# Ternary weights kept as signs with one late scale, a binarised weight written in one step, and new engine orders

## What was changed

- "prep 3" leaves each ternary weight as -1, 0 or 1: two VectorE passes over 128x1280 in place of four. Since relu(s h) squared is s squared times relu(h) squared for a positive s, the two scales come in as one factor, fc scale squared times proj scale, at the last residual addition ("store").
- "prep sums" works out this factor in two more one-column instructions.
- "prep 2" writes sign times alpha straight into the weight, where it first took the weight away and added it back.
- All four engine orders are new. "prep sums" and "prep 3" (0) now stand in the mixture-of-experts stage (names 1f gate, 1f route), "prep 3" (1) behind its last gate step. WARM has other places and 38 matmuls of ones instead of 61.

```diff
@@ -83,77 +83,78 @@
 PE_ORDER = [
...
-    ('1f router', 0), ('1f o', 1), ('1f gu', 0, 0), ('1f out', 1), ('1f gu', 0, 1), ('1f m', 0, 0), ('1f h', 1),
-    ('prep 2T',), ('1f router', 1), ('1f gu', 1, 0), ('1f m', 0, 1), ('3 k', 0), ('1f moe', 0), ('1f gu', 1, 1),
...
+    ('1f router', 0), ('1f gu', 0, 0), ('1f o', 1), ('prep 2T',), ('prep sums',), ('1f out', 1), ('1f gu', 0, 1),
+    ('1f h', 1), ('1f m', 0, 0), ('1f router', 1), ('1f gu', 1, 0), ('1f m', 0, 1), ('3 k', 0), ('1f moe', 0),
...
 DVE_ORDER = [
...
-    ('1 s', 1, 1), ('1 p', 1, 0), ('1 p', 1, 1), ('1f ask', 0), ('1f z', 0), ('prep sums',), ('prep 3', 0),
-    ('1f rows', 0), ('1f ask', 1), ('1f z', 1), ('1f s', 0, 0), ('1f s', 0, 1), ('1f rows', 1), ('prep 2',),
...
-    ('1f gate', 0, 1), ('1f router', 1), ('prep 3', 1), ('1f route', 1), ('2 ask', 0), ('1f gate', 1, 0), ('2 z', 0),
-    ('1f gate', 1, 1), ('2 s', 0, 0), ('2 av', 0, 0), ('2f ask', 0), ('2f z', 0), ('2 ask', 1), ('2 z', 1),
...
+    ('1 p', 1, 0), ('1 p', 1, 1), ('1f ask', 0), ('1f z', 0), ('1f rows', 0), ('prep 2',), ('masks', 0), ('1f ask', 1),
...
+    ('1f res', 1), ('masks', 1), ('1f h ask', 1), ('1f h', 1), ('prep sums',), ('prep 3', 0), ('1f gate', 0, 1),
+    ('1f router', 1), ('1f route', 1), ('1f gate', 1, 0), ('2 ask', 0), ('2 z', 0), ('2 s', 0, 0), ('1f gate', 1, 1),
+    ('prep 3', 1), ('2 av', 0, 0), ('2f ask', 0), ('2f z', 0), ('2 ask', 1), ('2 z', 1), ('3 ask', 0), ('2 s', 1, 0),
...
 ACT_ORDER = [
...
 POOL_ORDER = [
...
-WARM = {('0 zT', 0): 11, ('0 ref', 0): 1, ('0 ref rows', 0): 2, ('0 k', 0): 1, ('0f sel', 0): 1, ('0f onehot', 1): 1,
-        ('1 out', 0): 4, ('1 t', 1, 0, 0): 1, ('1f s', 0, 0): 4, ('1f kq', 1): 1, ('1f t', 0, 1, 0): 4,
-        ('1f o', 0): 5, ('1f t', 1, 0, 0): 1, ('prep 2T',): 1, ('1f moe', 0): 2, ('3 v', 1): 2, ('2 s', 0, 0): 1,
-        ('2f out', 0): 5, ('2 s', 1, 0): 1, ('2 t', 1, 0): 4, ('2 av', 1, 0): 1, ('3 s', 0, 0): 2, ('3 v', 0): 1,
-        ('3 t', 0, 3, 0): 1, ('3 ao', 1, 1): 1, ('3f zT', 0): 2}
+WARM = {('0 zT', 0): 1, ('0 ref', 0): 4, ('0 zT', 1): 1, ('prep sel',): 1, ('0f mod', 0): 1, ('1 k', 1): 1,
+        ('1 q', 0, 0): 1, ('1f s', 0, 0): 4, ('1f t', 0, 1, 0): 1, ('1f ao', 0, 0): 3, ('1f o', 0): 1,
+        ('1f ao', 1, 0): 1, ('2 t', 0, 0): 1, ('2 s', 1, 0): 1, ('2 t', 1, 0): 1, ('2 av', 1, 0): 1, ('3 s', 0, 0): 1,
+        ('2f zT', 1): 1, ('2f out', 1): 3, ('3 t', 0, 0, 0): 3, ('3f zT', 0): 1, ('3 out', 1): 3, ('3f zT', 1): 2}
 class Ring:
@@ -252,6 +252,7 @@
         weight_tmp, abs_tmp = w1q[:, 0:FB3 * WIDTH], w_out[:, 0:FB3 * WIDTH]
         totals, ternary, alpha = sb("totals", 2), sb("ternary", 6), sb("alpha", KB)
+        late = sb("late", 1)[:, :]
         ones, minus_half = sb("ones", P), sb("minus_half", 2)
@@ -793,6 +794,8 @@
                     V.tensor_scalar(scale, bank[:, 0:2], 1.0 / (FF3 * WIDTH), 1e-5, ALU.mult, ALU.max).then_inc(emptied(name), 1)
                     moved(vec, name)
                     V.tensor_scalar(thr, scale, 0.7, None, ALU.mult)
+                    now(V.tensor_scalar(late, scale[:, 0:1], scale[:, 0:1], None, ALU.mult))
+                    V.tensor_scalar(late, late, scale[:, 1:2], None, ALU.mult)
                     now(V.tensor_scalar(low, scale, -0.7, None, ALU.mult))
                 elif name == "prep 3":
@@ -800,9 +803,7 @@
                     w, tmp = W3F[("fc", "proj")[i]], weight_tmp
                     filled(vec, "prep query")
                     now(V.tensor_scalar(tmp, w, ternary[:, 4 + i:5 + i], None, ALU.is_lt))
-                    now(V.scalar_tensor_tensor(out=tmp, in0=w, scalar=ternary[:, 2 + i:3 + i], in1=tmp, op0=ALU.is_gt, op1=ALU.subtract))
-                    now(V.scalar_tensor_tensor(out=tmp, in0=tmp, scalar=ternary[:, i:i + 1], in1=w, op0=ALU.mult, op1=ALU.subtract))
-                    V.tensor_tensor(w, w, tmp, ALU.add).then_inc(w3f_ready, 1)
+                    V.scalar_tensor_tensor(out=w, in0=w, scalar=ternary[:, 2 + i:3 + i], in1=tmp, op0=ALU.is_gt, op1=ALU.subtract).then_inc(w3f_ready, 1)
                     vec.wait_ge(w3f_ready, i + 1)
                 elif name == "prep 2":
@@ -813,10 +814,8 @@
                     now(V.tensor_scalar(tmp, w, 0.0, 2.0, ALU.is_ge, ALU.mult))
                     for b in range(KB):
                         own = slice(b * WIDTH, (b + 1) * WIDTH)
-                        ins = V.tensor_scalar(tmp[:, own], tmp[:, own], -1.0, alpha[:, b:b + 1], ALU.add, ALU.mult)
-                    now(ins)
-                    now(V.tensor_tensor(tmp, tmp, w, ALU.subtract))
-                    V.tensor_tensor(w, tmp, w, ALU.add).then_inc(w2f_ready, 1)
+                        ins = V.tensor_scalar(w[:, own], tmp[:, own], -1.0, alpha[:, b:b + 1], ALU.add, ALU.mult)
+                    ins.then_inc(w2f_ready, 1)
                     vec.wait_ge(w2f_ready, 1)
                 elif name == "0 ask":
                     vec.wait_ge(x_loaded[s], 16)
@@ -1004,7 +1003,9 @@
                     moved(vec, name, s)
                     V.tensor_tensor(big[s][:, 1024:1024 + FF3], big[s][:, 0:FF3], big[s][:, 0:FF3], ALU.mult).then_inc(relu_squared[s], 1)
                 elif name == "store":
-                    update(s, "3f out")
+                    bank = filled(vec, "3f out", s)
+                    V.scalar_tensor_tensor(out=x[s][:, :], in0=bank[:, 0:WIDTH], scalar=late, in1=x[s][:, :], op0=ALU.mult, op1=ALU.add)\
+                        .then_inc(emptied("3f out", s), 1)
```

More of the change, by code:

```diff
@@ L85 @@
 PE_ORDER = [
[10 rows of a table removed]
[10 rows of a table added]
     ('1f rows', 1), ('1f t', 0, 0), ('1f t', 0, 1), ('1f qk', 1), ('1f av', 0, 0), ('1f s', 1), ('1f ao', 0, 0),
     ('1f o', 0), ('1f t', 1, 0), ('1f out', 0), ('1f t', 1, 1), ('1f av', 1, 0), ('1f h', 0), ('1f ao', 1, 0),
[9 rows of a table removed]
[9 rows of a table added]
 ]
 DVE_ORDER = [
[1 row of a table removed]
[1 row of a table added]
     ('0 s', 1, 0), ('0 s', 1, 1), ('0 ao', 0, 0), ('0f ask', 0), ('0f z', 0), ('0f zT', 0), ('0 ao', 1, 0),
[13 rows of a table removed]
[13 rows of a table added]
 ]
 ACT_ORDER = [
[17 rows of a table removed]
[18 rows of a table added]
 ]
 POOL_ORDER = [
-    ('0 ask', 0), ('0 ask', 1), ('prep sel',), ('masks', 1), ('0 z', 0), ('0 ref rows', 0), ('0 z', 1), ('0f ask', 0),
-    ('0 ref rows', 1), ('0f ask', 1), ('1 ask', 0), ('masks', 0), ('1 ask', 1), ('1f ask', 0), ('1f ask', 1),
[4 rows of a table removed]
+    ('0 ask', 0), ('0 ask', 1), ('masks', 1), ('0 z', 0), ('0 z', 1), ('prep sel',), ('0 ref rows', 0),
+    ('0 ref rows', 1), ('0f ask', 0), ('0f ask', 1), ('masks', 0), ('1 ask', 0), ('1 ask', 1), ('1f ask', 0),
[4 rows of a table added]
 ]
```

## The computation

```python
# layer 2, feed-forward
alpha = mean(abs(w), axis=1, keepdims=True)
bw = where(w >= 0, 1.0, -1.0) * alpha
return einsum('bsi,oi->bso', x, stop_gradient(bw - w) + w) + bias

# layer 3, feed-forward (w_fc 640x256, w_proj 256x640)
def ternarize_weight(w):
    abs_mean = maximum(mean(abs(w)), 1e-05)
    thr = 0.7 * abs_mean
    q = where(w > thr, 1, where(w < -thr, -1, 0))
    return w + stop_gradient(q * abs_mean - w)
h = einsum('bsd,hd->bsh', x, ternarize_weight(w_fc))
h = square(relu(h))
return einsum('bsh,dh->bsd', h, ternarize_weight(w_proj))
...
x = x + _L3_ffn_ref(_layernorm(x, axis=-1), L3_ffn_w_fc, L3_ffn_w_proj)
```

## Where the time went without the edit

| what | value |
|---|---|
| time, median of 3 runs | 199.35 us (199.02 to 199.45) |
| the profiled execution: its time / its span on the slowest core | 199.58 us / 197.7 us |
| spans of the 8 cores | 193.9 to 197.7 us |
| TensorE matmuls (PE) busy | 176.1 us, 89% of the span |
| VectorE (DVE) busy | 135.0 us, 68% |
| ScalarE (ACT) busy | 85.7 us, 43% |
| GpSimd (POOL) busy | 53.4 us, 27% |
| chain that ended last | PE 54%, DVE 22%, issue 7%, ACT 6%, POOL 5%, DMA 4% |

### Profiler output for the unedited kernel

The page is one execution under the profiler, slowest core; times in us unless marked ns, Lnnn a source line. Parts: engine busy times, 40 slices in busy tenths (PEclk is TensorE's granted clock), DMA queues, the critical chain, the costliest instruction groups (busy, mean ns, idle before and its releaser), DMA issues.

```text
span 197.7 us, 3838 instructions; the slowest of 8 cores (193.9 to 197.7 us)
## 1 busy us (share of the span) xinstructions
PE 176.1 (89%) x1328; PEld 137.6 (70%) x1328; DVE 135.0 (68%) x551; ACT 85.7 (43%) x209; POOL 53.4 (27%) x88
## 2 busy tenths in 40 slices
PE   7399999997899997999897889899798989998794
PEld 7299877975469785757686645485686756676683
DVE  0214978898768999898878275799555878585331
ACT  0323457834454969553181612351402363674130
POOL 3110295208200000100625502001022488873100
PEclk9958999999999999999999999999999999999999
DMA  6872899999820000000000000000000000000001
GB/s 139 168 250 44 257 255 361 354 327 341 345 103 3 0 2 0 0 3 0 0 3 2 2 0 0 3 0 0 0 0 3 2 0 3 0 5 0 0 3 53
DMA packets 5747, 14.99 MB, mean 76 GB/s; under 512 B 2528, under 2 KB 4192, under 8 KB 5216
## 3 DMA queue, kind: packets, MB, share of 16 engines
q1 hardware_dynamic: 5440, 14.33, 24.0%
q10 hardware_dynamic: 288, 0.41, 0.6%
HBM read 14.48 MB, written 0.26 MB: 75 GB/s over the span
## 4 chain that ended last, share of the span: by engine, by line
PE 54%; DVE 22%; issue 7%; ACT 6%; POOL 5%; DMA 4%; SPq 0%; POOLq 0%; DVEq 0%; ACTq 0%
PE general_psum L1019 11%; PE general_psum L1034 7%; PE general_psum L1026 6%; DMA w<-in_w 4%; PE score_psum L1034 4%; PE score_psum L1156 4%; PE general_psum L1296 4%; PE score_psum L1280 3%; DVE prob_rows L754 3%; POOL prob_rows L505 3%; PE general_psum L1232 3%; PE score_psum L1055 2%; PE general_psum L1041 2%; DVE big L975 2%; PE score_psum L1101 1%
## 5 line engine op out<-in xcount | busy, mean ns | idle before, releaser
L452 POOL TENSOR_TENSOR rstd<-var_eps,minus_half 128x1 f32<-128x1 f32 (+1 forms) x18 | 10.6, 591 | 101.4 <-DVE var_eps L715 101.4
L505 POOL TENSOR_TENSOR prob_rows<-prob_rows,peak 128x512 f32<-128x512 f32 x24 | 24.3, 1039 | 11.9 <-DVE peak L754 11.9
L1019 PE MATMUL general_psum<-const,prob_rows 128*128 128x128 f32 x194 | 26.4, 275 | 0.9 <-POOL prob_rows L505 0.4
L1019 PEld LDWEIGHTS general_psum<-const,prob_rows 128*128 128x128 f32 x194 | 21.7, 141 | 5.8 <-issue 5.1
L754 DVE CUSTOM_DVE_ANT_0 prob_rows<-score_psum,mask 128x128 f32<-128x128 f32 x98 | 21.5, 285 | 3.8 <-PE general_psum L1019 2.4
L609 ACT ACTIVATE probs<-general_psum 128x512 f32<-128x512 f32 x32 | 17.7, 597 | 9.3 <-PE general_psum L1019 9.2
L1041 PE MATMUL general_psum<-ones 128*128 128x128 f32 x106 | 18.8, 317 | 1.7 <-POOL ones L438 1.0
L1041 PEld LDWEIGHTS general_psum<-ones 128*128 128x128 f32 x106 | 16.6, 228 | 4.1 <-issue 2.0
L527 ACT ACTIVATE zT<-general_psum 128x256 f32<-128x256 f32 x20 | 7.7, 383 | 21.1 <-PE general_psum L1019 19.1
L1034 PE MATMUL score_psum<-wm,zT 128*128 128x512 f32 x32 | 14.5, 595 | 0.0
L527 ACT ACTIVATE big<-general_psum 128x512 f32<-128x512 f32 x16 | 8.9, 591 | 7.6 <-PE general_psum L1019 7.4
(11 more groups left out here) (228 smaller groups left out, 370.8 us busy)
## 6 DMA issues: line engine op xcount, KB each, us to landing
wm<-in_wm SPq DMA_DIRECT2D x1, 3072.0 KB, 28.4
w1o<-in_w1o SPq DMA_DIRECT2D x1, 2560.0 KB, 17.1
w1q<-in_w1q SPq DMA_DIRECT2D x1, 1280.0 KB, 15.7
w3f<-in_w3f SPq DMA_DIRECT2D x1, 1280.0 KB, 15.9
w1f<-in_w1f SPq DMA_DIRECT2D x1, 840.0 KB, 19.1
w<-in_w SPq DMA_DIRECT2D x1, 832.0 KB, 28.0
w<-in_w SPq DMA_DIRECT2D x1, 768.0 KB, 10.4
rows<-in_rows SPq DMA_DIRECT2D x1, 652.0 KB, 9.5
```

Of the source, the lines that this page charges most:

```text
L452: G.tensor_tensor(rstd[s][:, 0:n], var_eps[s][:, 0:n], minus_half[:, 0:n], ALU.pow).then_inc(power_out[s], 1)
L505: G.tensor_tensor(part, part, spread(top[:, a * 4:a * 4 + 4], P), ALU.subtract).then_inc(rows_lowered[s], 1)
L1019: ins = T.transpose(bank[:, b * P:b * P + P], source[:, b * P:b * P + P], ident)
```

## On the chip

The kernel now needs 0.8% less time.

The changed kernel takes 0.992 of the time of the kernel before, with a 95% interval of 0.990 to 0.994: from 199.35 us that is 197.8 us (197.4 to 198.2), a gain of 1.6 us where 4.0 were forecast. The comparison leaves out the executions in which some cores ran at a lower granted clock than the others: of 20 each, 11 of the changed kernel (its plain median is 208.38 us) and 2 of the kernel before, and why it is more often so in the changed kernel is open.

The account below looks back on a forecast made before the run. TensorE was taken to set the pace nearly everywhere, VectorE close behind: 199.35 - 2.2 - 0.5 - 1.0 - 0.5 + 0.3 = 195.4 us, between 191.8 and 199.3 us 8 times in 10.

Parts of the forecast that it names:

- The 3.06 us taken off VectorE's chain around 130 us give 2.2 us: Second ternary weight, around 130 us: two of four VectorE passes dropped, 2.2 of the 3.06 us counted as time gained.
- The two earlier preparations free 4.2 us of VectorE, worth 0.5 us: First ternary weight (3.06 us) and binarised weight (about 1.2 us), where TensorE leads: 0.5 us counted.
- The matmuls of ones: 61 fall to 38, said to be mostly in the opening; remaining 13 fewer are 4.5 us, 1 us counted.
- The strongest way to the other side: Opening: few ones keep TensorE at half clock longer; with worse-fitting orders near 200.5 us; slower by over 0.2% got 0.13.
- The new orders are worth perhaps 0.5 us, in the expert stage: Expert stage: prep steps moved behind the gates that the experts wait for, perhaps 0.5 us gained; not priced row by row.
- The late scale and two small instructions cost under 0.3 us: Last addition and the two small added instructions: a cost under 0.3 us, entered as 0.3 in the sum.

## Looking back

### Why the prediction was right in direction and wrong in size

The forecast was a gain of about 4 us, mostly from the shorter arithmetic; measured were 1.6 us. The gain is small because the arithmetic, which the change is named for, buys next to nothing: TensorE was full where VectorE's work was taken out. The arithmetic alone gave a ratio of 0.9987 (0.996 to 1.001). What the change does gain comes mainly from its reordering. Two pieces of that, put into the kernel before without the arithmetic, gave 0.990 (0.987 to 0.994), as much as the whole change with 0.992 (0.990 to 0.994): the matmuls of ones of the opening (multiplications whose result is thrown away), and the new engine orders of layer 3 with their matmuls of ones.

- *The 3.06 us taken off VectorE's chain around 130 us give 2.2 us.* This is the step that failed, and the largest term of the sum. The whole arithmetic alone gave 0.3 us (0.8 faster to 0.3 slower). With it the last expert weight was written 2.9 us sooner, at 132.08 us instead of 135.01, yet the last of VectorE's steps for the experts' gates, which uses it, started at 138.59 us, against 138.58 before. TensorE was busy 6.00 of 6.00 us in both halves of the stretch from 126 to 138 us, with and without the change, and delivered that gate's product only at 137.9 us. The prediction had seen TensorE 9.33 us of 10 busy there and took off only 0.9 us for it. The chain of waits names one releaser; here two engines came due together, and the other one was full.
- *The two earlier preparations free 4.2 us of VectorE, worth 0.5 us.* They were part of the same run; all the arithmetic together shortened the traced work behind the opening by 0.2 us (168.3 to 168.1 us), and by 0.4 us where layer 3 had its new order (167.3 to 166.9).
- *The matmuls of ones: 1.0 us from the 13 fewer behind the opening, and none from the opening.* Fewer by count are 14 behind the opening (46 to 32) and 9 in it (15 to 6: 13 go and 4 come), so it isn't true that most go in the opening. With all the old ones put back into the changed kernel, the work between the opening and layer 3 took 1.0 us longer (124.5 us instead of 123.5). But the old engine orders did that work in 123.6 us with all their ones, so the gain only pays back what the new orders cost there. The opening, counted as zero, was worth 1.1 us (0.4 to 1.7) when its ones were changed alone. That the 1.0 us counted is near this is chance.
- *The strongest way to the other side was that fewer ones keep the clock at half for longer.* The sign was wrong: with the opening's new ones alone the kernel was 1.1 us faster. The engine is indeed slow in the first 10 us with few ones, but it has almost no real work there. With eleven ones it had risen too early: on six of eight cores the clock was at half again when the first weights came, and it was 0.50 to 0.54 from 10 to 16 us on the latest core. With one at the start and four right ahead of the weights all eight cores did the first matmuls on weights at half clock, as forecast, but not for longer: from there to the first keys' matmul it was at most 4.6 us, where the kernel before took up to 5.3, and 4.2 in the mean of the cores in both. This half of the opening's change gave 0.5 us alone (0.0 to 0.9), most of it on the slowest core; the other half, three ones fewer on the chain, gave nothing alone (0.5 us faster to 1.0 slower). How the first half gains is argued from the traces, and the two halves don't add up to the 1.1 us with any certainty. The Trainium skill, "TensorE: Matmul & The Clock Gate", Part 1 (The HAM clock gate), says that "the default state is throttled, and activity releases the throttle". The matmuls' durations agree: the first matmul of ones takes 0.80 us, at full clock 0.39. The Trainium skill tells under the same title, in "HAM oscillation — how this bites in real kernels", of waits for data that throttle the engine again. The trace agrees on the latest core of the kernel before: TensorE was busy 0.19 us from 8 to 10 us, waiting for its weights, and the granted clock fell to 0.76 in that stretch and 0.50 in the next. Two other cores kept the full clock through a wait of 1.69 us.
- *The new orders are worth perhaps 0.5 us, in the expert stage.* They gave 1.2 us in layer 3, from the division of layer 2's second attention to the end (44.5 to 43.3 us with the same arithmetic), and nothing that can be measured in the middle. In layer 3 one group of eight transposes moved ahead of the last scores. These come 0.4 us later for it, and the first stream's output 1.2 us sooner behind them (3.60 us instead of 4.76), so 0.8 us sooner on the whole; the rest is gained behind. The order does it and not its matmuls of ones: with the old ones put back into the changed kernel the stretch took 43.4 us.
- *The late scale and two small instructions cost under 0.3 us.* With the arithmetic alone the last stretch was 44.5 us, before 44.6: no cost is seen.

The sum of about 4 us was thus made of the wrong terms: 2.7 us of arithmetic, 1.0 of ones and 0.5 of orders, less 0.3. Measured were, each against the kernel before, 0.3 us for the arithmetic alone, with an interval that holds zero, and 2.0 us (1.2 to 2.7) for the opening's ones and layer 3's orders together, against 1.6 us (1.2 to 2.0) for the whole change. Whether the rest of the change costs or gives something stays open in the times; the intervals don't tell 0.990 from 0.992. In the traces the work behind the opening is 168.3 us before, 167.3 with the two pieces and 166.8 with the whole change, so the rest gives 0.5 us there. Either the new orders cost something in the opening, which was not tried by itself, or the intervals hide the 0.5 us.

That the short arithmetic is needed for the new orders is also shown: the new orders and ones with the old arithmetic took 1.055 (1.050 to 1.060) of the time of before, since the four passes then stand ahead of a gate and leave TensorE idle, 2.5 of 10 us, and its clock fell later to 0.66 in a stretch of 10 us. Undoing the arithmetic in the changed kernel would credit it with 12 us; doing it alone credits it with 0.3 us, which can't be told from zero.

### What to carry to other kernels

When a chain of waits shows an engine for 3 us, look at what else the step after it needs, and when that is ready: if the other engine is busy for the whole stretch, count nothing. Judge one part of a change both by doing it alone and by undoing it, since orders tuned around a part make its absence look costly. Where matmuls only keep TensorE busy, look whether the clock they raise is still up when the real work comes; the durations of equal matmuls over the first 20 us show it. Look at every core: one pair of cores differed by 1.4 us where the mean of eight didn't differ.

### What the runs showed of the hardware

Matmuls of ones can run too early. On one core, after 4.90 us of them and pauses of 1.05 and 2.21 us, the clock had been up and was at half again when the weights came; so it was on six of the eight cores, and two kept it. After 0.80 us of them, a pause of 4.4 to 5.5 us and another four matmuls (1.91 us at half clock) right ahead of the weights, all eight cores did the first eight records on weights at half clock for most of the time (1.64 to 2.08 us, at full clock 1.06), and by these durations the clock rose between 1 and 4 us into the real work, an estimate.

The granted clock's column can read 1.00 in the opening while the engine runs at half clock. In the kernels with few ones it read 1.00 for the first 10 us, while four matmuls of ones took 1.91 us, against 1.06 us at full speed (two took 1.06 us in the kernel before where the column said 0.50). The mean clock of a core, 1.000 against 0.983, then flatters such a kernel; durations of one repeated instruction don't.

With the new orders and the old arithmetic, the clock fell in the middle of the kernel, to 0.66 in a stretch of 10 us in which the engine was 3.8 us idle. A late operand cost twice there, as idle time and as slow matmuls behind it.
